# A language-model block without hardware loops: wider attention clamps, the layer norm and bias on GpSimd, and a gate stage that only transposes stored rows

### Which function is being tuned?

```
h = round(clip(emb / ws, -127, 127))[x] * ws           # x: 64 sequences of 256 tokens, D = 192
h1 = h + attention(layernorm(h))                       # 12 heads of 16
    Q, V = split(xn @ W_qkv.T)                         # queries are the keys too
    dist = sqrt(max(|q|^2 + |k|^2 - 2 q.k, 0)); A = softmax(-dist / 4); (A @ V) @ W_out.T + b_out
xn = layernorm(h1)
scores = sigmoid(xn @ gate_weight.T)                   # 16384 tokens, 16 experts
each expert takes its top 2048 tokens: (silu(x Wg) * (x Wu)) Wd * score, added to their rows (F = 768)
out = h1 + experts + shared expert (F = 384)
```

### What does the change do?

All hardware loops become straight-line code. In attention, four heads are made in three banks of 512 columns (two fills of two heads' 256 columns, one of four heads' 128 columns), so that VectorE clamps nine times 512 columns per sequence in place of twelve times 384; the copy of the transposed chunks goes from ScalarE to VectorE; the bias is added to the residual rows by GpSimd in place of four matmuls; and GpSimd does the second layer norm and its f16 split behind each sequence (power -0.5 in place of root and reciprocal), and the packed rows are stored from there. The gate stage loads the packed rows, four loads ahead, transposes them, and copies them straight to their place. In the diff, longer runs of removed lines are left out; they stand in the kernel above.

```diff
...
+        return 0 <= self.c < n
+def run_steps(n, lead, lag, step):
+    for i in range(-lead, n + lag):
+        step(At(i))
+def need(eng, sem, value):
+    if value > 0:
         eng.wait_ge(sem, value)
-        if apart is not None and not isinstance(value, int):
-            eng.sem_inc(apart, 1)
...
+            def add_bias(t):
+                if t.live(NB):
+                    a = t.slot(2)
+                    if t.c == 0:
+                        pool.wait_ge(bias_in, 16)
+                    pool.wait_ge(hb_in[a], t.use(2, 16, 16))
+                    nc.gpsimd.tensor_tensor(hb[:, a], hb[:, a], bias[:, None, :].to_broadcast([P, STEPS, D]),
+                                            ALU.add).then_inc(hb_done, 1)
+            def split_out(t):
+                if t.live(NB):
+                    pool.wait_ge(att_done, t.times(2, 2))
+                    need(pool, xt_done, t.times(1, 0))
                     nc.gpsimd.tensor_copy(pack[:, :, 0:D], att[:]).then_inc(hi_done, 1)
                     pool.wait_ge(hi_done, t.times(1, 1))
                     nc.gpsimd.tensor_tensor(pack[:, :, D:2 * P], att[:, :, P:D], pack[:, :, P:D], ALU.subtract)
                     nc.gpsimd.tensor_tensor(pack[:, :, 2 * P:PACK], att[:, :, 0:P], pack[:, :, 0:P],
                                             ALU.subtract).then_inc(lo_done, 1)
-            run_steps(pool, NB, 0, post, R, step)
+            def norm(t):
+                if not t.live(NB):
+                    return
+                a = t.slot(2)
+                pool.wait_ge(h1_done, t.times(1, 1))
+                pool.wait_ge(aggr_done, t.times(1, 1))
+                nc.gpsimd.tensor_scalar(var[:], mv[:, a, :, 1], EPS, None, ALU.add).then_inc(var_done, 1)
+                pool.wait_ge(var_done, t.times(1, 1))
+                nc.gpsimd.tensor_tensor(rstd[:], var[:], minus_half[:], ALU.pow).then_inc(rstd_done, 1)
+                pool.wait_ge(rstd_done, t.times(1, 1))
+                need(pool, xlo_done, t.times(1, 0))
+                for s in range(STEPS):
+                    last = nc.gpsimd.tensor_scalar(work[:, s], h1[:, a, s], mv[:, a, s, 0:1], rstd[:, s:s + 1],
+                                                   ALU.subtract, ALU.mult)
+                last.then_inc(xn_done, 1)
+                pool.wait_ge(xn_done, t.times(1, 1))
+                need(pool, pack_out[a], t.use(2, 16))
+                nc.gpsimd.tensor_copy(xpack[:, a, :, 0:D], work[:]).then_inc(xhi_done, 1)
+                pool.wait_ge(xhi_done, t.times(1, 1))
+                nc.gpsimd.tensor_tensor(xpack[:, a, :, D:2 * P], work[:, :, P:D], xpack[:, a, :, P:D], ALU.subtract)
+                nc.gpsimd.tensor_tensor(xpack[:, a, :, 2 * P:PACK], work[:, :, 0:P], xpack[:, a, :, 0:P],
+                                        ALU.subtract).then_inc(xlo_done, 1)
+            def step(i):
+                add_bias(i.back(out))
+                split_out(i.back(out))
+                norm(i.back(post))
+            run_steps(NB, 0, post, step)
...
-            run_steps(sp, NB, 1, post, R, step)
+                    sp.dma_start(h1_dram[t.c], h1[:, a]).then_inc(h1_out[a], 16)
+                t = i.back(post + 2)
+                if t.live(NB):
+                    a = t.slot(2)
+                    sp.wait_ge(xlo_done, t.times(1, 1))
+                    rows = pack_dram[SEQ * t.c:SEQ * t.c + SEQ, 0:PACK // 2].rearrange("(s p) d -> p s d", p=P)
+                    sp.dma_start(rows, xpack[:, a].bitcast(U32)).then_inc(pack_out[a], 16)
+            run_steps(NB, 1, post + 2, step)
             for a in range(2):
...
-            def distances(i, heads):
+            def fill(i, f):
                 if not i.live(NB):
                     return
...
+                a, g, kind = i.slot(2), f // 3, f % 3
+                if f == 0:
+                    pe.wait_ge(stack_in[a], i.use(2, 16 * LOADS, 16 * LOADS))
+                need(pe, clamped, i.times(FILLS, f - 2))
+                if kind < 2:
+                    for j in range(2):
+                        h = 4 * g + 2 * kind + j
+                        last = pe.matmul(d_ps[kind][:, j * SEQ:(j + 1) * SEQ], fixed[:, a, h, 0:P], moving[:, a, h, :],
+                                         start=True, stop=True)
+                else:
+                    for j in range(4):
+                        h = 4 * g + j
+                        last = pe.matmul(d_ps[2][:, j * P:(j + 1) * P], fixed[:, a, h, P:SEQ], moving[:, a, h, P:SEQ],
+                                         start=True, stop=True)
+                last.then_inc(dist_mm, 1)
...
             def project(r):
                 if r.live(NB):
                     pe.wait_ge(chunks_done, r.times(1, 1))
...
+                    pe.wait_ge(att_done, r.times(2, 2))
                     for s in range(STEPS):
                         for c, (w, x) in enumerate(CHUNKS):
...
+                            last = pe.matmul(x_ps[:, s * D:(s + 1) * D], chunks[:, x, s * P:(s + 1) * P], w_out[:, w, :],
+                                             start=c == 0, stop=c == len(CHUNKS) - 1)
                     last.then_inc(wo_done, 1)
             def step(i):
...
+                v, r, p = i.back(lag), i.back(out), i.back(post)
+                fill(i, 0)
+                fill(i, 1)
                 turn(v, 0)
-                distances(i, (7,))
-                project(i.back(post))
-                distances(i, (8,))
+                fill(i, 2)
+                turn_pack(p)
+                fill(i, 3)
                 turn(v, 1)
                 values(v, 0)
-                distances(i, (9,))
-                turn_pack(r)
+                fill(i, 4)
+                project(p)
+                fill(i, 5)
                 turn(v, 2)
                 values(v, 1)
-                distances(i, (10, 11))
+                fill(i, 6)
+                turn_out(r, 0)
+                fill(i, 7)
                 values(v, 2)
-
-            pe.wait_ge(bias_lo, 2)
-            run_steps(pe, NB, 0, post, R, step)
+                turn_out(r, 1)
+                fill(i, 8)
+            run_steps(NB, 0, post, step)
...
-            def clamp(i, heads):
+            def clamp(i, f):
                 if not i.live(NB):
                     return
...
+                g, kind = f // 3, f % 3
+                dve.wait_ge(dist_mm, i.times(FILLS, f + 1))
+                if kind == 0:
+                    need(dve, pv_done, i.times(3, g + 1 - 3 * R))
+                if kind < 2:
+                    into = dist[i.slot(R)][:, 4 * g + 2 * kind:4 * g + 2 * kind + 2, 0:SEQ]
+                else:
+                    into = dist[i.slot(R)][:, 4 * g:4 * g + 4, SEQ:W]
+                nc.vector.tensor_scalar(into, d_ps[kind][:].rearrange("p (h n) -> p h n", n=SEQ if kind < 2 else P), 0.0, None,
+                                        ALU.min).then_inc(clamped, 1)
...
+            def keep_chunks(r):
+                if r.live(NB):
+                    dve.wait_ge(xt_done, r.times(1, 1))
+                    need(dve, wo_done, r.times(1, 0))
+                    nc.vector.tensor_copy(chunks[:], c_ps[:, 0:3, :]).then_inc(chunks_done, 1)
             def add_rows(r):
                 if r.live(NB):
                     a = r.slot(2)
                     dve.wait_ge(wo_done, r.times(1, 1))
-                    dve.wait_ge(hb_in[a], r.use(2, 16, 16))
+                    dve.wait_ge(hb_done, r.times(1, 1))
                     need(dve, h1_out[a], r.use(2, 16, 0))
+                    need(dve, xn_done, r.times(1, -1))
                     nc.vector.scalar_tensor_tensor(out=h1[:, a], in0=x_ps[:, 0:STEPS * D].rearrange("p (s d) -> p s d", d=D),
                                                    scalar=inv, in1=hb[:, a], op0=ALU.mult, op1=ALU.add).then_inc(h1_done, 1)
                     dve.wait_ge(h1_done, r.times(1, 1))
...
             def aggregate(r):
                 if r.live(NB):
-                    need(dve, stat_done, r.times(1, 1), apart)
+                    dve.wait_ge(stat_done, r.times(1, 1))
                     for s in range(STEPS):
-                        last = nc.vector.bn_aggr(moments[:, s, :], stats[:, s, :])
+                        last = nc.vector.bn_aggr(mv[:, r.slot(2), s, :], stats[:, s, :])
                     last.then_inc(aggr_done, 1)
...
+            def step(i):
+                v, r, p = i.back(lag), i.back(out), i.back(post)
+                clamp(i, 0)
+                clamp(i, 1)
+                keep_turned(v, 0)
+                clamp(i, 2)
+                keep_chunks(p)
+                clamp(i, 3)
+                keep_turned(v, 1)
+                clamp(i, 4)
+                clamp(i, 5)
+                keep_turned(v, 2)
+                add_rows(p)
+                clamp(i, 6)
                 normalise(r, 0)
-                clamp(i, (2, 3, 4))
+                aggregate(p)
+                clamp(i, 7)
                 normalise(r, 1)
...
+                clamp(i, 8)
```

(103 more changed lines are left out.)

232 lines of the change are left out of this document (47 added, 185 removed).

### Where does the old version spend its time?

How to read it: one execution, slowest core, us unless ns; L and a number is a source line. 1 busy time by engine, 2 the same in 40 slices (tenths; PEclk the granted TensorE clock), 3 DMA queues, 4 the chain that set the end, 5 groups by cost and what they waited for, 6 DMA issues and landing times. The chain is left out here.

```text
span 2918.4 us, 68861 instructions
## 1 busy us (share of the span) xinstructions
PE 2609.0 (89%) x23640; PEld 1674.8 (57%) x23640; DVE 2044.1 (70%) x4817; ACT 1637.1 (56%) x2142; POOL 1024.3 (35%) x1108
## 2 busy tenths in 40 slices
PE   5888699999999965799993999999999999999997
PEld 3454256666666645566662666666566666666664
DVE  6887689889888856688874666666666666666653
ACT  5777499889888944433331444444444444444443
POOL 5776101111111124200001444545554544544543
PEclk9999689999999985699995999999999999999998
DMA  4666565555555429632223233333343333333222
GB/s 135 183 188 180 119 130 135 129 128 137 122 128 126 107 75 317 203 91 79 84 80 110 50 59 73 70 71 70 72 75 69 63 50 72 71 70 70 44 42 22
DMA packets 241099, 299.25 MB, mean 103 GB/s; under 512 B 45344, under 2 KB 209568, under 8 KB 240800
## 3 DMA queue, kind: packets, MB, share of 16 engines
q1 hardware_dynamic: 185504, 230.25, 29.0%
q0 software_dynamic: 55296, 65.05, 13.6%
HBM read 179.32 MB, written 103.28 MB: 97 GB/s over the span
## 5 line engine op out<-in xcount | busy, mean ns | idle before, releaser
L1598 POOL DMA_INDIRECT out<-experts_y,experts_ids x256 | 404.4, 1580 | 419.7 <-DVE experts_y L1697 361.2
L972 ACT CAST experts_h_hi<-experts_h_ps 128x512 f16<-128x512 f32 x384 | 224.7, 585 | 511.8 <-DVE experts_h_ps L982 503.6
L936 PE MATMUL experts_g_ps<-experts_chunks,experts_wgu 128*128 128x512 f16 x1920 | 478.7, 380 | 12.2 <-issue 10.6
L936 PE MATMUL experts_u_ps<-experts_chunks,experts_wgu 128*128 128x512 f16 x1920 | 478.3, 380 | 0.3
L982 DVE SCALAR_TENSOR_TENSOR experts_h_ps<-experts_u_ps,experts_silu 128x512 f32<-128x512 f32 x384 | 267.9, 698 | 277.7 <-PE experts_u_ps L936 260.1
L776 DVE TENSOR_SCALAR att_dist<-att_d_ps 128x384 f32<-128x384 f32 x768 | 389.3, 546 | 70.4 <-PE att_d_ps L665 70.3
L951 PE MATMUL experts_y_ps<-experts_wd,experts_h_hi 128*128 128x192 f16 x3072 | 411.9, 246 | 3.1 <-DVE experts_h_lo L990 1.2
L990 DVE TENSOR_TENSOR experts_h_lo<-experts_h_ps,experts_h_hi 128x512 f16<-128x512 f32 x384 | 264.6, 689 | 204.1 <-ACT experts_h_hi L972 204.1
L951 PE MATMUL experts_y_ps<-experts_wd,experts_h_lo 128*128 128x192 f16 x1536 | 377.9, 246 | 0.0
L1585 POOL DMA_INDIRECT experts_rows<-packs,experts_ids x256 | 248.8, 972 | 269.3 <-issue 140.8
L951 PEld LDWEIGHTS experts_y_ps<-experts_wd,experts_h_hi 128*128 128x128 f16 x3072 | 276.7, 98 | 107.6 <-DVE experts_h_lo L990 36.9
(11 more groups left out here) (218 smaller groups left out, 4813.6 us busy)
## 6 DMA issues: line engine op xcount, KB each, us to landing
att_moving<-stack SPq DMA_DIRECT2D x128, 192.0 KB
att_fixed<-stack SPq DMA_DIRECT2D x256, 96.0 KB
values<-emb_vals SPq DMA_DIRECT2D x64, 204.0 KB
att_vals<-values SPq DMA_DIRECT2D x64, 204.0 KB
h<-emb_h SPq DMA_DIRECT2D x64, 192.0 KB
att_hb<-h SPq DMA_DIRECT2D x64, 192.0 KB
h<-att_h SPq DMA_DIRECT2D x64, 192.0 KB
gates_h<-h SPq DMA_DIRECT2D x32, 384.0 KB, 4.1
```

The source lines that it names most:

```text
L936: last = pe.matmul(ps[:], w[:, s, f * P:(f + 1) * P], chunks[:, x, :], start=c == 0, stop=c == len(CHUNKS) - 1)
L972: self.nc.scalar.copy(self.h_hi[:, f % 3], self.h_ps[:]).then_inc(self.hi_done, 1)
L1598: nc.gpsimd.indirect_dma_start(out=out_dram, in_=y[:, a, s, :], in_offset=None, compute_op=ALU.add, out_offset=bass.IndirectOffsetOnAxis(a ...
```

### What were the times without the change?

| | before |
|---|---|
| median of 3 runs | 2917.53 us |
| time of the profiled execution, its span | 2920.38 us, 2918.4 us |
| PE busy | 2609.0 us (89%) |
| DVE busy | 2044.1 us (70%) |
| ACT busy | 1637.1 us (56%) |
| POOL (GpSimd) busy | 1024.3 us (35%) |
| mean DMA rate | 103 GB/s |
| instructions | 68861 |

### What was predicted before the run?

It took DVE to bound attention at 10.4 us per sequence and PE's work the gate stage at about 65 us. Sum: 2917.5 - 35 (attention) - 60 (gates) - 15 (experts) - 15 (embedding) = about 2792 us, 8 in 10 between 2745 and 2842.

### Did it help?

The kernel now needs 4.7% less time.

The changed kernel took 2782.68 us (median of 4 runs, 2780.18 to 2784.72), the kernel before 2918.78 us on the same chip. The ratio is 0.9529, with a 95% interval of 0.9515 to 0.9542: 136 us less.

A forecast was written before the change was run, and what follows sets the result against it.

The forecast's parts named there:

- Gate stage, 60 us forecast: Gate stage: about 125 us at DMA share 0.95; one of three 12.6 MB transfers left, about 40 us; saves about 60 us.
- TensorE as the new limit at 2.0 us per block and a granted clock of 0.50, 65 us in all: Gate stage: PE's own work, 2.0 us per block at granted clock 0.50, bounds it at about 65 us.
- Attention, 35 us forecast: Attention: 10.9 us per sequence falls to 10.4 as PE and ACT get slack, about 35 us less over 64 sequences.
- GpSimd at about 5 us per sequence, hidden: Attention: GpSimd's work grows from 1.6 us per sequence to about 5, still hidden.
- The slower ending that the forecast named: Attention: GpSimd takes over 13 us per sequence or holds up DVE at SBUF; about 2950 us; chance of slower 0.05.
- Embedding, 15 us forecast: Embedding, where GpSimd runs its gathers in series: may win 10 to 20 us, entered in the sum as 15.
- experts, 15 forecast: Experts: without loops some 12 us of issue idle before the first group and a little elsewhere go, 15 us.

### Why was the prediction right, and which steps missed?

The forecast was 2792 us (2745 to 2842), and the time is 2782.7. Its sum took 125 us off; measured are 136. **The gain has two causes of about equal size: writing out the loops is worth 65 us (the kernel before with only that changed took 2855.8 us), and a gate stage that only turns stored rows is worth about 67 us more (129.1 to 62.1 us between the same two marks).** The second has two parts that overlap, moving the layer norm with its split behind attention onto GpSimd, and copying the chunks straight to their place instead of through a ring buffer and a store. With the norm put back in the gate stage the kernel took 2840.4 us, 58 more; with the ring put back 2814.3 us, 32 more. Taken first, the norm is worth 34 of the 67 us and the ring 12. The 512-column clamps add about 9 us, and 8 us are given back in the drain of attention, its last steps, in which no new sequence comes in.

- **Gate stage, 60 us forecast, 67 to 70 measured.** That two of three streams of 12.6 MB go (the load of the residual rows and the store of the chunks) was right, but the forecast took the transfers for the only limit because of a DMA share of 0.95. DVE stood close behind: with the loops written out, leaving out one of the three streams gave 12 us, since DVE then was busy for 81.4 of 90 us. It was held up there by GpSimd's subtractions: with these left out its normalisation went from 646 to 376 ns in the mean, and the stage fell by another 14 us from first transpose to last logits. Taking away the norm as well moved both limits. With the norm gone, one stream put back costs 33 us.
- **TensorE as the new limit at 2.0 us per block and a granted clock of 0.50, 65 us in all: the limit was right, the clock and the time wrong.** TensorE waited for the packed rows in only 4.7 of the 47 us of blocks, but the forecast carried the low clock of 1.2 GHz over. PE, busy for 13.8 of 25 us before, was busy for 35.7 of 40 after, the granted clock rose to 0.94 of 2.4 GHz, and a mean transpose went from 308 to 234 ns. The 32 blocks took 47 us from first transpose to last logits, 1.5 us each. That the stage as a whole came near the 65 us, with 62.1, is luck: the forecast left out the 11.6 us between the last moments of attention and the first transpose.
- **Attention, 35 us forecast, 34 measured: the amount held, the reason did not.** The forecast read 10.9 us per sequence as the steady period, and put the gain down mostly to the lighter PE and ACT. But 10.9 was the mean of 10.6 and of one sequence of 15 to 16 us at each turn of the loop. It knew the turns only as 2 to 4% less busy time than in the stretch from 400 to 500 us, which it took for straight-line code; the loop begins at about 471 us. Writing out the loops alone gave 30 of the 34 us. The wider clamps add 9 us, and the drain takes most of that back: with 384 columns put back the period was 10.47 us, against 10.52 in the kernel before without loops, and with 512 it is 10.32, as forecast within 0.1. The lighter PE and ACT, the chunk copy on DVE and the new order together thus gave some 3 us. DVE was named rightly as the limit (96.5% busy).
- **The drain was left out.** From the last clamp to the last moments it takes 85.3 us after and 76.9 before. With the norm taken off GpSimd it still takes 83.4. In the drain of the changed kernel four of the last nine sequences follow at 10.7 us, where before three of the last six followed at 8.1 and three at less. TensorE there waits 18.5 us for GpSimd's split of the attention output, with and without the norm on GpSimd, where it had waited 0.6. GpSimd without the norm is idle for 63.9 of 83 us there, so neither norm nor bias add is the likely cause; the new order on TensorE, which asks for the split right after the step that feeds it, is what the records point to. No run tried it.
- **GpSimd at about 5 us per sequence, hidden: under-sized, but hidden.** It takes 6.9 us of 10.3 (67.3 of 100 us busy), because a scaled row operation takes 1015 ns and the power 722 ns on two columns. The slower ending that the forecast named, GpSimd over 13 us or in DVE's way, did not come: PE, DVE and ACT had the same busy time with and without its norm, and first to last clamp took 625.6 and 624.4 us.
- **Embedding, 15 us forecast, 19 to 21 measured, and experts, 15 forecast, 13 measured.** Both held in kind. In the embedding the gather's wait behind the copy of its ids shrank from 0.86 to 0.27 us a step, and the step from 4.35 to 4.09 us; in the experts 12.8 us went, with the loops alone written out too, and 10.6 of them stood as issue idle before five matmuls of their first group.

### What carries over to other kernels?

Look at the longest of equal steps, not only at their mean: here the regular outlier was the loop's turn, and writing the loop out removed it. A stage at a DMA share of 0.95 can have an engine limit just below it, so taking bytes away alone may give a third of what they seem to cost (12 us here where 35 to 40 were expected); look at what is second before summing. Work that reads what a previous stage still holds in SBUF, placed on an engine that idles there, can cost next to nothing (here 1 us in the steady part), where in a stage of its own, with its loads and stores, it cost 58 us. And where a software pipeline is drained, an order of work that suits its steady part can wait for what it just asked for.

### What did the runs show of the hardware?

- A turn of a long hardware loop (eight sequences of attention) left PE idle for 2.8 to 3.5 us and the pipeline behind by 4 to 6 us, while the embedding's short loop showed no such turn.
- A DVE operation of 128x192 f32 from SBUF to SBUF with two pointer scalars takes 371 to 380 ns with GpSimd's subtractions left out, but up to 1205 ns beside GpSimd's 1167 ns subtraction. It is held until the GpSimd instruction ends, not slowed in proportion: all 59 that started during a subtraction or within 9 ns of its start ended 112 to 118 ns after it, the 19 that started over 130 ns ahead of one took 375 to 381 ns, and the median of all stayed at 380. The Trainium skill (SBUF — State Buffer, "SBUF: two separate sides") describes the pair of ports that both engines share as "an exclusive lock, not a bandwidth split". By that rule the held ones wait for the whole GpSimd instruction, and the trace agrees, with those 112 to 118 ns and with none over 380 once the subtractions were left out.
- DVE's operations in attention did not suffer from GpSimd at 67% busy: DVE was busy for 96.5 of 100 us with GpSimd at 67 and at 25, and the clamps from PSUM took 679 ns, no more than the copy of the same width before.
- The same f16 copy of 128x768 from PSUM took 787 ns on ACT and 548 on DVE.
